# A four-layer network on eight cores: one engine splits the next weights, six load buffers of 512 columns, and heads taken in pairs in two attention stages

**Profiler page.** The page is one execution under the profiler, slowest core; times in us unless marked ns, Lnnn a source line. Parts: engine busy times, 40 slices in busy tenths (PEclk is TensorE's granted clock), DMA queues, the critical chain, the costliest instruction groups (busy, mean ns, idle before and its releaser), DMA issues. The chain is left out here.

```text
span 1325.1 us, 15662 instructions; the slowest of 8 cores (1301.9 to 1325.1 us)
## 1 busy us (share of the span) xinstructions
PE 942.3 (71%) x5216; PEld 458.0 (35%) x5224; DVE 917.2 (69%) x1512; ACT 666.7 (50%) x1244; POOL 399.6 (30%) x369
## 2 busy tenths in 40 slices
PE   3688769784455577774988678898745868656757
PEld 1233334331122122221532234454424633244335
DVE  4557772767687599989797668788858867553450
ACT  2667543653465366654687454533655318632411
POOL 2511120220544144535552432200000039724400
PEclk9667677878678788887999779999878888977869
DMA  7100000000631111115910100010220014323200
GB/s 213 49 0 0 24 8 0 26 7 25 223 127 56 40 32 33 32 33 172 294 51 9 55 17 1 1 64 31 97 82 0 1 56 146 94 68 109 82 9 16
DMA packets 25953, 79.14 MB, mean 60 GB/s; under 512 B 4465, under 2 KB 6130, under 8 KB 21906
## 3 DMA queue, kind: packets, MB, share of 16 engines
q1 hardware_dynamic: 19458, 67.38, 15.9%
q10 hardware_dynamic: 6416, 10.76, 3.0%
HBM read 69.20 MB, written 0.52 MB: 53 GB/s over the span
## 5 line engine op out<-in xcount | busy, mean ns | idle before, releaser
L288 POOL TENSOR_SCALAR ss_below<-ss_unit 128x1024 uint8<-128x1024 f32 x256 | 287.6, 1124 | 513.0 <-PE psum L314 435.1
L311 PE MATMUL psum<-ss_stack,ss_minus 128*64 128x512 f16 x1024 | 244.9, 436 | 145.2 <-ACT ss_error L358 114.9
L394 DVE TENSOR_REDUCE ss_errors<-ss_error 128x16 f32<-128x1024 f32 x256 | 298.9, 1211 | 39.6 <-ACT ss_error L358 35.1
L358 ACT ACTIVATE ss_error<-psum 128x512 f32<-128x512 f32 x512 | 272.9, 609 | 79.4 <-PE psum L314 48.1
L314 PE MATMUL psum<-ss_below,ss_add 128*64 128x512 fp8e4 x1024 | 242.2, 429 | 0.0
L311 PEld LDWEIGHTS psum<-ss_stack,ss_minus 128*64 128x64 f16 x1024 | 71.2, 117 | 313.4 <-issue 241.5
L314 PEld LDWEIGHTS psum<-ss_below,ss_add 128*64 128x64 bf16 x1024 | 75.0, 121 | 30.3 <-issue 18.3
L2219 POOL CAST gq_ident<-ident 128x128 f16<-128x128 f32 x1 | 0.3, 291 | 229.5 <-POOLq L64 229.5
L769 PE MATMUL psum<-gat_probs_t,gat_feat 128*64 128x512 f32 (+1 forms) x128 | 59.1, 619 | 12.7 <-ACT gat_sum_t L853 12.7
L925 DVE COPY gat_probs_t<-psum 128x512 f32<-128x512 f32 (+1 forms) x32 | 17.7, 553 | 55.6 <-PE psum L757 55.6
L1768 DVE MAX8 th_top<-th_work 128x8 f32<-128x512 f32 x80 | 54.8, 685 | 0.1
(11 more groups left out here) (441 smaller groups left out, 1924.4 us busy)
## 6 DMA issues: line engine op xcount, KB each, us to landing
ss_w<-in_w_quantised SPq DMA_DIRECT2D x16, 512.0 KB, 4.0
ss_stack<-ss_halves ACTq DMA_DIRECT2D x64, 128.0 KB, 2.6
bf_whole<-in_d_w SPq DMA_DIRECT2D x4, 1024.0 KB, 7.4
le_store<-in_d_w SPq DMA_DIRECT2D x4, 1024.0 KB
lw_wq<-in_Wq SPq DMA_DIRECT2D x4, 1024.0 KB, 8.3
out_weights<-in_Wo SPq DMA_DIRECT2D x4, 1024.0 KB, 6.5
ss_w<-in_w_quantised SPq DMA_DIRECT2D x4, 1024.0 KB, 5.1
ss_unit<-in_w_quantised SPq DMA_DIRECT2D x4, 1024.0 KB, 5.6
```

Source lines behind the costliest of these rows:

```text
L288: self.nc.gpsimd.tensor_scalar(self.below[:, n % self.RING, :], self.unit[:, g % self.UNITS, :], -1.0 / (FIRST + s), QMAX, ALU.mult, ALU.a ...
L311: nc.tensor.matmul(acc[half(row), :], self.minus[:], self.stack[:, g % self.UNITS, row, at], start=True, stop=False)
L358: self.nc.scalar.activation(self.error[:, n % self.ERRORS, k * 512:(k + 1) * 512], self.psum[:, self.bank_of[2 * n + k], :], ACT.Square, b ...
L394: nc.vector.tensor_reduce(self.errors[:, g % 2, :, s], self.blocks(self.error[:, n % self.ERRORS, :]), AX.X, ALU.add).then_inc(self.summed, 1)
```

**Old kernel.**

- median of 3 runs: 1326.73 us (1325.93 to 1327.01)
- profiled execution: 1326.93 us
- span of the slowest core (of 1301.9 to 1325.1): 1325.1 us
- busy: TensorE, VectorE, ScalarE, GpSimd: 942.3, 917.2, 666.7, 399.6 us
- graph attention, 190 to 325 us: TensorE busy, granted clock: 104.68 of 135 us, 0.81
- latent stage, 775 to 960 us: TensorE, VectorE busy, granted clock: 155.35, 148.40 of 185 us, 0.93
- experts, 1165 to 1285 us: TensorE, ScalarE, GpSimd busy, granted clock: 76.15, 36.87, 35.50 of 120 us, 0.74

**Computes.**

```python
# layer 0, attention over a graph: 2 layers of 8 heads, 512 nodes, 64 features per head
feat = einsum('nf,hfo->hno', x, W)
e = leaky_relu(attn_self[:, :, None] + attn_neigh[:, None, :]) + MASK_VAL * (1 - adj)
alpha = softmax(e)
out = elu(concat_heads(einsum('hnm,hmo->hno', alpha, feat) + b))
# layer 1, latent attention: 16 heads, R = 64, 128 latent columns
scores = einsum('bhsr,bhlr->bhsl', q_r, k_r)
ctx_c = einsum('bhsl,bld->bhsd', softmax(scores), kv_rope)
# layer 1, feed-forward: each block of 64 weights tries 16 scales and keeps the best one
# layer 2, feed-forward: 8 experts of 192 columns, the best 2 of each row
h = silu(einsum('th,eih->eti', x, gate_w)) * einsum('th,eih->eti', x, up_w)
out = einsum('eth,te->th', einsum('eti,ehi->eth', h, down_w), coeff)
# layer 3, feed-forward: x @ W0.T, gelu, @ W1.T; W0 is 2048 x 512, W1 is 512 x 2048
```

**Change tried.** In the experts stage GpSimd writes both the high part and the remainder (`pool_alone`, which grouped attention uses already); ScalarE has no part in it. The buffers become six of 512 columns in place of two of 1024, so the first weight is taken in 16 pieces of 512 in place of 8 of 1024, and the second in 16 of 512 as before. In graph attention a pair of heads is multiplied together, alternating between the two column halves, every second round and ahead of the round's transposes. In the latent stage a step takes one tile of both heads of a pair in place of both tiles of one head, so that the two scores use different halves of the contraction rows; the value products and what follows move one round later.

```diff
                     def multiply(h):
-                        u = l * H + h
+
+                        if h % 2 == 0:
+                            return
+                        u, i = l * H + h, h // 2
                         pe.wait_ge(copied_v, upto(u, 2))
                         pe.wait_ge(copied_a, upto(u, 2))
-                        if h % 2 == 0:
-                            wait(pe, sum_copied, upto(l - 1, PAIRS) if h == 0 else upto(l, PAIRS, h // 2))
-                        half = slice(h % 2 * FO, (h % 2 + 1) * FO)
+                        wait(pe, sum_copied, upto(l - 1, PAIRS) if i == 0 else upto(l, PAIRS, i))
                         for m in range(NT):
-                            last = nc.tensor.matmul(psum[half, PV, 0:nt * P], feat[:, m, h * FO:(h + 1) * FO],
-                                                    probs_t[:, h % 2, m, 0:nt * P], start=(m == 0), stop=(m == NT - 1))
-                        last.then_inc(pv_mm, 1)
-
-                    rounds(l, lambda k: search.slots(search.pe_slot, pe, k), ((turn, 0), (spread, 2)), ((multiply, -1),))
+                            for hh in range(2):
+                                half = slice(hh * FO, (hh + 1) * FO)
+                                at = (2 * i + hh) * FO
+                                last = nc.tensor.matmul(psum[half, PV, 0:nt * P], feat[:, m, at:at + FO],
+                                                        probs_t[:, hh, m, 0:nt * P], start=(m == 0), stop=(m == NT - 1))
...
-        probs = st.sbuf("lat_probs", [P, 2, OT, N])
-        probs_t = st.sbuf("lat_probs_t", [P, 2, NT, OWN])
-        nmx = st.sbuf("lat_nmx", [P, 2, OT])
-        den = st.sbuf("lat_den", [P, 2, OT])
-        rden = st.sbuf("lat_rden", [P, 2, OT])
+        probs = st.sbuf("lat_probs", [P, 2, 2, N])
+        probs_t = st.sbuf("lat_probs_t", [P, 2, 2, NT, OWN])
+        nmx = st.sbuf("lat_nmx", [P, 2, 2])
+        den = st.sbuf("lat_den", [P, 2, 2])
+        rden = st.sbuf("lat_rden", [P, 2, 2])
...
-                def score(h):
-                    pe.wait_ge(proj_copied, h // 2 * 2 + 2)
-                    half = slice(h % 2 * R, (h % 2 + 1) * R)
-                    for t in range(OT):
-                        wait(pe, probs_ready, upto(h - 1, OT, t + 1))
-                        nc.tensor.matmul(psum[:, SCORES + t, :], q_cur[half, h // 2 % 2, t * P:(t + 1) * P],
-                                         k_cur[half, h // 2 % 2, :], start=True, stop=True).then_inc(s_mm, 1)
-
-                def turn(h):
-
-                    pe.wait_ge(norm_ready, h + 1)
-                    for m in range(NT):
-                        if m == 0:
-                            wait(pe, copied_a, h)
-                        if m == 2:
-                            wait(pe, copied_v, h)
-                        for t in range(OT):
-                            at = m % 2 * OWN + t * P
-                            last = nc.tensor.transpose(psum[:, TURNED + m // 2, at:at + P],
-                                                       probs[:, h % 2, t, m * P:(m + 1) * P], ident[:])
-                        if m % 2:
-                            last.then_inc(turned, 1)
+                def score(u):
+
+
+                    p, tile = u // 2, u % 2
+                    pe.wait_ge(proj_copied, 2 * p + 2)
+                    wait(pe, probs_ready, upto(u - 1, 2))
+                    for hh in range(2):
+                        half = slice(hh * R, (hh + 1) * R)
+                        nc.tensor.matmul(psum[:, SCORES + hh, :], q_cur[half, p % 2, tile * P:(tile + 1) * P],
+                                         k_cur[half, p % 2, :], start=True, stop=True).then_inc(s_mm, 1)
+
+                def turn(u):
+
+                    pe.wait_ge(norm_ready, u + 1)
+                    for hh in range(2):
+                        wait(pe, (copied_a, copied_v)[hh], u)
+                        for m in range(NT):
+                            last = nc.tensor.transpose(psum[:, TURNED + hh, m * P:(m + 1) * P],
+                                                       probs[:, u % 2, hh, m * P:(m + 1) * P], ident[:])
+                        last.then_inc(turned, 1)
 
                 def multiply(h):
-                    pe.wait_ge(copied_v, h + 1)
-                    pe.wait_ge(copied_a, h + 1)
+                    pe.wait_ge((copied_a, copied_v)[h % 2], h // 2 * 2 + 2)
                     wait(pe, lat_copied, h)
                     for m in range(NT):
-                        last = nc.tensor.matmul(psum[:, PV, 0:OWN], v_cur[:, m, :], probs_t[:, h % 2, m, :],
+                        last = nc.tensor.matmul(psum[:, PV, 0:OWN], v_cur[:, m, :], probs_t[:, h // 2 % 2, h % 2, m, :],
                                                 start=(m == 0), stop=(m == NT - 1))
                     last.then_inc(pv_mm, 1)
...
                        ((score, 1), (project_q, 3), (project_k, 2), (turn, 0)),
-                       ((multiply, -1), (put_out, -2)))
+                       ((multiply, -2), (put_out, -3)))
...
+                def exponentials(u):
+                    wait(act, turned, upto(u - 2, 2))
+                    wait(act, rden_ready, upto(u - 2))
+                    for hh in range(2):
+                        act.wait_ge(max_ready, upto(u, 2, hh + 1))
+                        nc.scalar.activation(probs[:, u % 2, hh, :], psum[:, SCORES + hh, :], ACT.Exp,
+                                             bias=nmx[:, u % 2, hh:hh + 1],
+                                             accum_out=den[:, u % 2, hh:hh + 1]).then_inc(probs_ready, 1)
...
-                       ((exponentials, 1), (copy_lat, -1)))
+                       ((exponentials, 1), (copy_lat, -2)))
...
-                def copy(h):
-                    wait(dve, pv_mm, upto(h - 2))
-                    dve.wait_ge(turned, upto(h, 2))
-                    nc.vector.tensor_copy(probs_t[:, h % 2, 2:4, :].rearrange("p m n -> p (m n)"),
-                                          psum[:, TURNED + 1, :]).then_inc(copied_v, 1)
+                def copy(u):
+                    p, tile = u // 2, u % 2
+                    wait(dve, pv_mm, upto(2 * p - 3))
+                    dve.wait_ge(turned, upto(u, 2))
+                    nc.vector.tensor_copy(probs_t[:, p % 2, 1, :, tile * P:(tile + 1) * P],
+                                          psum[:, TURNED + 1, :].rearrange("p (m n) -> p m n", m=NT)
+                                          ).then_inc(copied_v, 1)
...
-                       ((maxima, 1), (copy, 0), (take, 0)), ((normalise, 1), (add_out, -2), (take, 0)))
+                       ((maxima, 1), (copy, 0), (take, 0)), ((normalise, 1), (add_out, -3), (take, 0)))
...
-    RING = 2
-
-    def __init__(self, nc, st, tag, turns, widest, *weights):
-        self.nc, self.turns = nc, turns
+    def __init__(self, nc, st, tag, turns, widest, ring, *weights):
+        self.nc, self.turns, self.RING = nc, turns, ring
...
                 pool.wait_ge(coeff_ready, 1)
                 for k in range(CH - SPLIT_FROM):
-                    split.pool_turn(pool, k)
+                    split.pool_alone(pool, k)
 
...
                         nc.scalar.activation(logits[:], logits[:], ACT.Exp).then_inc(exp_ready, 1)
-                    if k >= SPLIT_FROM:
-                        split.act_turn(act, k - SPLIT_FROM)
 
...
-                              lambda st, turns: SplitWork(nc, st, "s0", turns, 1536, (io["moe_gate"], *gate),
+                              lambda st, turns: SplitWork(nc, st, "s0", turns, 1536, 2, (io["moe_gate"], *gate),
                                                           (io["moe_up"], *up), (io["moe_down"], *down)),
...
-                                  lambda st, turns: SplitWork(nc, st, "s1", turns, 1024, (io["W0g"], *w_in), (io["W1g"], *w_out)),
+                                  lambda st, turns: SplitWork(nc, st, "s1", turns, 512, 6, (io["W0g"], *w_in), (io["W1g"], *w_out)),
```

More of the change, by code:

```diff
@@ L761, in multiply @@
                     def multiply(h):
-                        u = l * H + h
+                        if h % 2 == 0:
+                            return
+                        u, i = l * H + h, h // 2
                         pe.wait_ge(copied_v, upto(u, 2))
                         pe.wait_ge(copied_a, upto(u, 2))
-                        if h % 2 == 0:
-                            wait(pe, sum_copied, upto(l - 1, PAIRS) if h == 0 else upto(l, PAIRS, h // 2))
-                        half = slice(h % 2 * FO, (h % 2 + 1) * FO)
+                        wait(pe, sum_copied, upto(l - 1, PAIRS) if i == 0 else upto(l, PAIRS, i))
                         for m in range(NT):
-                            last = nc.tensor.matmul(psum[half, PV, 0:nt * P], feat[:, m, h * FO:(h + 1) * FO],
-                                                    probs_t[:, h % 2, m, 0:nt * P], start=(m == 0), stop=(m == NT - 1))
-                        last.then_inc(pv_mm, 1)
```

(50 more changed lines are left out.)

**Effect.** Faster: a run takes 3.0% less time than it did.

The changed kernel takes 1285.35 us (median of four) where the kernel before takes 1326.33 us beside it: ratio 0.9695, 95% interval 0.9656 to 0.9734, about 40 us less.

What follows compares the result with a forecast made beforehand. TensorE was taken to set graph attention's pace, with VectorE nearly as busy in the latent stage and ScalarE's in-order copies holding the experts. Gains of 16, 7 and 9 us, together 32 us, gave 1295 us, range 1274 to 1313 us.

Steps and rivals of the forecast that it cites:

- 16 us were expected of graph attention: Graph attention: alternating column halves halves 59.1 us of value products, most of a 12.7 us wait goes; 16 us counted.
- 7 of the latent stage: Latent stage: row halves side by side take 16 us off 32 us of scores; VectorE nearly as busy, so 7 us.
- The experts term: Experts stage: moving ScalarE's weight copies (18.2 us, 34.6 us waiting for loads) to GpSimd frees the path; 9 us.
- GpSimd was forecast to take 72 us: Experts stage: 35.5 us of subtractions plus 36 us of casts at half ScalarE's pace, ending well before the stage.
- the slow side of the forecast: Experts stage: GpSimd casts at a third of its subtracting pace, 142 us, holding the last stage some 30 us; slower 0.04.
- 42 us of TensorE's time at stake: Graph attention: about 29 us from halved products plus most of the 12.7 us copy wait; under half counted, 16 us.
- The prediction's other side: Slow GpSimd casts, plus back-to-back search slots stalling TensorE and eating the pairs' gain: about 1340 us; slower 0.04.

**Why the prediction was right, and where two of its terms were wrong.**

The forecast was 1295 us, 1274 to 1313 us; 1285.35 us was measured. The direction and the sum held, the parts did not: 16 us were expected of graph attention, 7 of the latent stage, 9 of the experts; measured were 0, 10 and 27 (with what follows the experts). That the total came so close is luck: 16 us too many in one stage stand against 18 and 3 too few in the two others.

**The main cause of the 40 us is ScalarE in the experts stage.** Before, it cast the next stage's weights between its own steps, through two load buffers. A buffer came free only after GpSimd's subtraction (the load queue waited 70.3 us for these), so ScalarE waited 34.6 us for loads, and what its stage needed stood behind those waits: at one place TensorE idled 11.37 us for a 0.36 us copy. The experts shrank from 95.7 to 65.8 us. It took both things to make the loss, few buffers and an engine on the stage's path waiting for them, and either cure removes it: with six buffers alone, ScalarE still casting, the stage took 64.4 us; with GpSimd casting through the old two buffers, 65.2 us. With two buffers of half the size ScalarE waited 44.9 us, and the stage took 103.7 us.

**The experts term was mis-sized by a factor of three (9 us against 27).** The mechanism was the one named, ScalarE freed of the casts and of their waits, but it was priced below the waits directly in view (VectorE waited 22.7 us for ScalarE). The stalls also reached TensorE, and the granted clock of the stage was 0.77 of full speed with them and 0.97 without; about the same 405 matmuls kept TensorE busy for 68.93 and 57.01 us. At the longest stall the granted clock was 1.00 ahead of 11.37 us of idle time and 0.50 behind it. Nor did the forecast see that six buffers alone were enough: it counted on the casts leaving ScalarE.

**GpSimd was forecast to take 72 us and to be done in time.** It took 38.0 us for the subtractions and 22.1 us for the casts, 60.1 us. Its casts are quick (0.69 us for 512 columns, 1.19 for a subtraction), so the slow side of the forecast, casts at a third of the subtractions' pace, did not come. But, against the forecast, it was not done in time: all engines meet at the end of the stage, and the last pieces hold them there, 4.5 us in place of 1.1. GpSimd's last subtraction ends 0.9 us before the next part's first step; in the kernel before it ended 20.3 us before it. Experts and what follows them took 111.2 us before, 80.1 with six buffers alone, 84.3 with the whole change (84.2 in the kernel with graph attention's products put back): once there are six buffers, the move to GpSimd gives about 4 us back.

**Graph attention: halving the products was right, counting it as time was wrong.** The forecast put 42 us of TensorE's time at stake, half of the value products and their wait for ScalarE's copy, and counted on 16 us of it as time. The products fell from 59.1 to 28.1 us and that wait went, and yet the stage stayed at 246.5 us (245.7 before). The forecast took the products' length and did not look at their place: the pair now stands ahead of the transposes that VectorE and ScalarE wait for, and in one odd round of the trace the transposes started 3.4 us after the exponentials that release them. With the pair put back behind the transposes, beside the exponentials, the stage took 231.0 us, 14.7 less than before: about the 16 us, but not in the kernel that was forecast. That edit also sets the search slots apart again. The prediction's other side had named those, set back to back, as what would eat the gain, and TensorE's waits for the search did rise from 3.7 to 21.5 us; with the pair put back they were still 17.9 us, so most of the 15.5 us between the two kernels is put down to the place, which is argued and not shown apart.

As to why the halving was to be had: two products that use different halves of the array overlap here, in columns (59.1 to 28.1 us) and in rows (1.98 to 1.13 us for four score passes). The Trainium skill, page "TensorE: Matmul & The Clock Gate", section "Part 3: Packing small matmuls — row/col tiling", describes such products running concurrently in one array; these rows agree.

**The latent stage: 7 us forecast, 10 measured** (231.0 to 220.9 us, and 221.1 us with this part of the change alone). The mechanism is borne out by TensorE's time on the scores, 34.6 to 18.9 us; that it accounts for all 10 us is not shown, since the value products also move a round later.

**What to carry to other kernels.**

A load for the next stage should not be something that an engine on this stage's path waits for in its own order: give the ring enough buffers that the wait never comes, or give the work to an engine with nothing else to do, and check what that engine holds up where the stage ends. When an operation gets shorter, ask between which two others it now stands: half the time between two steps that wait for each other bought nothing here, and the same half beside them came with 15 us.

**What the runs showed that was not expected.**

VectorE's subtraction of the experts' hidden values has both inputs in SBUF. Beside a GpSimd subtraction it stretches. In the kernel before, the five that meet none take 0.41 to 0.43 us on core 0, six beside one 1.17 us each, and one beside a subtraction of 1024 columns 2.14 us:

```profile
1211.03 3.42 POOL L2122 TENSOR_TENSOR w_low<-s_whole,w_high 128x1024 bf16<-128x1024 f32 x2 [2.69 <-ACT w_high L2108]
...
1211.29 2.14 DVE L2668 TENSOR_TENSOR moe_hidden_low<-moe_product,moe_hidden_high 128x256 f16<-128x256 f32 x1 [6.00 <-ACT moe_hidden_high L2597]
```

VectorE's products with one input in PSUM do not (mean 415 ns before, 420 after). The Trainium skill, page "GPSIMD Engine Reference", section "1. Specifications", says that GpSimd shares its SBUF interfaces with VectorE and that contention arises with VectorE instructions that have two SBUF inputs; the trace agrees. In the changed kernel, with all pieces of 512 columns, none took more than 1.15 us on this core, and the mean fell from 939 to 660 ns, although GpSimd was busier in the stage (54.40 against 35.50 us).
